# Five PSUM banks for jobs and another order of one attention period

## What was changed

The jobs get five banks in the place of four. The scores get three in the place of four: units a0 and a1 share the third, units b0 to b2 share the first two. In a period, Aa0 stands with Aa1 behind K3. The statistics of ln1 come behind K3 and its norm behind the scores of b1. Tb0 comes right behind o and the statistics of ln2, and the norm of ln2 before K4; R of b1 goes behind K4. Ab0 goes behind the scores of b2. R of b2 goes before the job a, and q before aT, with v last.

```diff
--- before.py
+++ after.py
@@ -107,35 +107,35 @@
         o += job(t - 1, "x3T")
     if nxt:
         o += rest(t + 1, "a1") + job(t + 1, "Ta0")
-    o += job(t, "v2_0") + score(t, "b0")
-    if nxt:
-        o += both(t + 1, "Aa0")
-    o += both(t, "K2")
-    if pre:
-        o += [("stat", "ln1", t + 2)]
+    o += job(t, "v2_0") + score(t, "b0") + both(t, "K2")
     if nxt:
         o += job(t + 1, "Ta1")
     o += rest(t, "b0") + both(t, "K3")
     if pre:
+        o += [("stat", "ln1", t + 2)]
+    if nxt:
+        o += both(t + 1, "Aa0", "Aa1")
+    o += job(t, "v2_1") + score(t, "b1")
+    if pre:
         o += [("norm", "ln1", t + 2)]
     if nxt:
-        o += both(t + 1, "Aa1")
-    o += job(t, "v2_1") + score(t, "b1")
+        o += job(t + 1, "o") + [("stat", "ln2", t + 1)]
+    o += job(t, "Tb0")
     if nxt:
-        o += job(t + 1, "o") + norm(t + 1, "ln2")
-    o += rest(t, "b1") + job(t, "Tb0") + both(t, "K4", "Ab0")
+        o += [("norm", "ln2", t + 1)]
+    o += both(t, "K4") + rest(t, "b1") + job(t, "v2_2")
     if nxt:
         o += job(t + 1, "x2T")
-    o += job(t, "v2_2") + score(t, "b2") + job(t, "Tb1")
+    o += score(t, "b2") + both(t, "Ab0") + job(t, "Tb1") + rest(t, "b2")
     if nxt:
         o += job(t + 1, "a")
     else:
         o += job(t, "gl0")
-    o += rest(t, "b2") + both(t, "Ab1")
+    o += both(t, "Ab1")
     if pre:
-        o += job(t + 2, "xT", "k") + job(t, "Tb2") + job(t + 1, "aT") + job(t + 2, "v") + both(t, "Ab2") + job(t + 2, "q")
+        o += job(t + 2, "xT", "k") + job(t, "Tb2") + job(t + 2, "q") + job(t + 1, "aT") + both(t, "Ab2") + job(t + 2, "v")
     elif nxt:
-        o += job(t, "g00", "Tb2") + job(t + 1, "aT") + job(t, "g01") + both(t, "Ab2") + job(t, "g02")
+        o += job(t, "g00", "Tb2", "g01") + job(t + 1, "aT") + both(t, "Ab2") + job(t, "g02")
     else:
         o += job(t, "u00", "Tb2", "gt0") + [("exps", 0, t)] + job(t, "u01") + both(t, "Ab2") + job(t, "u02") + [("top", 0, t)]
     o += job(t, "o2") + [("stat", "ln3", t)]
@@ -159,7 +159,7 @@
 
 
 STEPS = first_steps() + [s for t in range(NT) for s in period(t)] + last_steps(NT - 1)
-JB = 4
+JB = 5
 NTH = {kind: {(n, t): c for c, (n, t) in enumerate((n, t) for k, n, t in STEPS if k == kind)} for kind in ("job", "S")}
 UNITS = list(NTH["S"])
 NJOBS, NUNITS = len(NTH["job"]), len(UNITS)
@@ -167,7 +167,7 @@
 
 def score_banks(name):
 
-    return range(int(name[1]), int(name[1]) + 1) if name[0] == "a" else range(2 - 2 * (int(name[1]) % 2), 4 - 2 * (int(name[1]) % 2))
+    return range(2, 3) if name[0] == "a" else range(2)
 
 
 def build(nc, x, ctxT, consts, wqT, wkvT, woutT, waT, lnw, mw, qrT, wvbT, woT,
@@ -280,11 +280,11 @@
         ident, mask = cst[:, C_ID:C_ID + P], cst[:, C_MASK:C_MASK + SQ]
         eps5, eps6 = cst[:, C_EPS5:C_EPS5 + 1], cst[:, C_EPS6:C_EPS6 + 1]
 
-        s_all = hold.enter_context(nc.psum_tensor("s_all", [P, 4, 512], fp32))
+        s_all = hold.enter_context(nc.psum_tensor("s_all", [P, 3, 512], fp32))
         job_bank = [hold.enter_context(nc.psum_tensor(f"job_bank{k}", [P, 512], fp32)) for k in range(JB)]
-        slots_bank = s_all[:, 3]
+        slots_bank = s_all[:, 2]
         gu_bank, turn_bank, eo_bank = [s_all[:, k] for k in range(2)], job_bank[0:2], job_bank[2:4]
-        last_bank = [s_all[:, 2], slots_bank, *turn_bank, *gu_bank, *eo_bank]
+        last_bank = [job_bank[4], slots_bank, *turn_bank, *gu_bank, *eo_bank]
 
 
         PER = {}
```

## The program it belongs to

```python
x = x + xattn(layernorm(x), ctx)        # 16 heads of 32; causal, so of 1601 context rows only 64 count
x = x + attn(layernorm(x))              # q_c = rms(x @ q_a.T) (192), k_latent = rms(..) (128), k_rope (64)
                                        # 20 heads: scores of 192 + 64 columns, causal softmax, v of 64, o_w
x = x + moe(layernorm(x))               # softmax over 64 experts, top 6, silu(g) * u @ down; one shared expert
# softmax(s) = exp(s - max(s)) / sum(exp(s - max(s)))
```

## Where the time went without the edit

| what | us |
|---|---|
| median of 3 runs | 931.53 (930.85 to 933.08) |
| the profiled execution, its own time | 930.52 |
| its span in the trace | 928.7 |
| TensorE busy | 826.6 (89%) |
| VectorE busy | 391.5 (42%) |
| ScalarE busy | 253.0 (27%) |
| GpSimd busy | 256.5 (28%) |

### Profiler output for the unedited kernel

One profiled execution on the slowest core, in us unless ns is written; L12 is line 12 of the kernel. 1 busy time (PEld: TensorE's weight loads), 2 busy tenths in 40 slices (PEclk: granted clock), 3 DMA queues, 4 the chain that ended last, 5 costly groups with the idle time before them and its releaser, 6 DMA issues.

```text
span 928.7 us, 15410 instructions
## 1 busy us (share of the span) xinstructions
PE 826.6 (89%) x6176; PEld 581.5 (63%) x6176; DVE 391.5 (42%) x877; ACT 253.0 (27%) x462; POOL 256.5 (28%) x221
## 2 busy tenths in 40 slices
PE   5898999989898898999999997989898998899892
PEld 4675665666666665664644565767676766677761
DVE  2465462745637365452557632322222222222234
ACT  2345252442524335233312011212121121122110
POOL 2201212120021211100003423444454454454440
PEclk9999999999999999999999998999999999999997
DMA  9560000000000000210005148999999999999858
GB/s 345 214 237 3 12 2 1 13 1 13 2 1 13 1 13 1 85 36 1 12 1 195 66 164 290 291 306 310 322 277 301 288 283 301 292 301 302 238 75 282
DMA packets 33526, 136.78 MB, mean 147 GB/s; under 512 B 5172, under 2 KB 6708, under 8 KB 29376
## 3 DMA queue, kind: packets, MB, share of 16 engines
q1 hardware_dynamic: 19280, 106.94, 31.4%
q0 software_dynamic: 14192, 29.08, 15.2%
HBM read 114.53 MB, written 25.69 MB: 151 GB/s over the span
## 4 chain that ended last, share of the span: by engine, by line
PE 42%; DMA 27%; issue 14%; DVE 10%; POOL 3%; ACT 3%; SPq 0%; POOLq 0%; DVEq 0%; ACTq 0%
DMA sums<-arena 22%; PE job_bank L932 7%; PE job_bank L967 4%; DMA arena<-x3n_rows,arena 4%; PE job_bank L903 3%; PE job_bank L908 3%; PE job_bank L975 2%; PE s_all L1104 2%; PE job_bank L926 2%; PE job_bank L1010 2%; PE job_bank L1034 2%; PE s_all L1059 2%; DVE mx L675 2%; DVE arena L672 2%; POOL sums L495 1%
## 5 line engine op out<-in xcount | busy, mean ns | idle before, releaser
L1104 PE MATMUL s_all<-arena 128*128 128x128 f32 x1536 | 186.6, 279 | 0.4 <-ACT arena L596 0.4
L1104 PEld LDWEIGHTS s_all<-arena 128*128 128x128 f32 x1536 | 181.3, 196 | 1.1 <-issue 1.1
L495 POOL DMA_INDIRECT sums<-arena x63 | 99.9, 1586 | 170.2 <-DVE arena L827 137.0
L457 POOL TENSOR_TENSOR arena<-arena,rden 128x512 f32<-128x512 f32 (+1 forms) x40 | 38.3, 957 | 375.7 <-DVE rden L681 375.7
L817 DVE TENSOR_TENSOR arena<-arena,s_all 64x256 f32<-64x256 f32 x64 | 22.8, 356 | 220.7 <-ACT arena L606 220.7
L526 ACT COPY arena<-job_bank 128x512 f32<-128x512 f32 (+3 forms) x146 | 72.5, 505 | 119.0 <-PE job_bank L903 27.6
L596 ACT COPY arena<-job_bank 128x512 f32<-128x512 f32 x64 | 37.4, 586 | 177.4 <-PE job_bank L1091 177.4
L635 DVE COPY arena<-job_bank 128x384 f32<-128x384 f32 (+4 forms) x120 | 67.2, 566 | 37.3 <-PE job_bank L1034 22.2
L486 POOL DMA_INDIRECT arena<-x3n_rows,arena x64 | 67.3, 1051 | 43.8 <-issue 36.2
L1091 PEld LDWEIGHTS job_bank<-cst,arena 128*128 128x128 f32 x256 | 29.8, 142 | 76.6 <-DMA arena<-x3n_rows,arena 49.0
L1091 PE MATMUL job_bank<-cst,arena 128*128 128x128 f32 x256 | 40.3, 281 | 35.8 <-DMA arena<-x3n_rows,arena 34.0
(11 more groups left out here) (126 smaller groups left out, 1061.4 us busy)
## 6 DMA issues: line engine op xcount, KB each, us to landing
arena<-experts_w SPq DMA_DIRECT2D x32, 2304.0 KB, 10.6
arena<-mw SPq DMA_DIRECT2D x5, 960.0 KB, 15.6
arena<-woT SPq DMA_DIRECT2D x1, 2560.0 KB, 11.1
sums<-arena SPq DMA_DIRECT2D x10, 256.0 KB, 10.0
x3n_rows<-arena SPq DMA_DIRECT2D x9, 256.0 KB, 2.0
sums<-x_all SPq DMA_DIRECT2D x2, 1024.0 KB, 10.7
arena<-sums SPq DMA_DIRECT2D x2, 1024.0 KB, 6.2
x_all<-sums SPq DMA_DIRECT2D x8, 256.0 KB, 5.7
```

The costliest lines, as they stand in the source:

```text
L495: nc.gpsimd.indirect_dma_start(sums[e % 2], bass.IndirectOffsetOnAxis(row_of[:, e:e + 1], 0), eo[:, e % G], None, compute_op=ALU.add).then ...
L1104: last = mm(gu_bank[r % 2][:, m * P:(m + 1) * P], w[:, k, m], gxT[:, r % 2, k * P:(k + 1) * P], start=k == 0, stop=k == KD - 1)
```

## Measured

Faster: a run takes 3.4% less time than it did.

| | kernel before | changed kernel |
|---|---|---|
| median, first comparison | 931.19 us (924.29 to 933.08) | 898.51 us (896.52 to 900.99) |
| ratio, 95% interval | | 0.9663 (0.9606 to 0.972) |
| median, second comparison | 926.57 us (920.82 to 931.17) | 902.26 us (899.7 to 908.23) |
| ratio, 95% interval | | 0.9721 (0.9657 to 0.9784) |
| profiled execution, span in the trace | 930.52 us, 928.7 us | 897.13 us, 895.3 us |

Faster by 32.7 us in the first comparison, by 24.3 us in the second. A run more than 1.5% above the fastest of its kernel counts as slow and is left out of the ratios; there is one, of 942.8 us, with the banks alone.

The account below looks back on a forecast made before the run. TensorE was taken to set the pace, its waits being what can be saved: 3.5 us x 6 full periods = 21 us, plus about 2.4 us for the last tiles, so 931.5 - 23.4 = 908 us, range 901 to 919.

Parts of the forecast that it names:

- The wait of the first product for v2: In each attention period, 1.20 us waiting for K1x's bank, which ScalarE has just copied; goes with five banks.
- the 0.15 us left to the scores: The next scores after v2's first product still need K1x, so 0.15 us of waiting stays.
- The wait of Ab0: 1.67 us for VectorE's copy of Tb0; goes, with over 4 us of products now between Tb0 and Ab0.
- The wait of k for the bank of "a": 2.00 us until a's normalisation ends; k runs at once, the wait moves to Tb2 with 0.8 us left.
- one clause of the forecast: Tb2's sum now precedes a's chain on VectorE; no size of its own given.
- The strongest way to the other side: Shared score banks and Aa1's bank make TensorE wait 4 us or more a period, ending at 933 us; slower, chance 0.04.
- six full periods: In attention, waits of 4.87 us a period fall to about 1.0; with the allowance, 3.5 us x 6 = 21 us.
- the two last tiles: Their Ab0 waits, about 2 x 1.2 = 2.4 us, go as well.
- The 0.4 us set aside for small new waits: Allowance of 0.4 us a period, taken off the gain of each full period.

Follow-up runs that it names:

- the banks alone: Five job banks and three shared score banks with the old order of the period, against the kernel before; 934.65 us, ratio 0.9997.

## Looking back

### Why the prediction was wrong: right waits, too small a sum, and a range without the scatter

The main cause of the gain is that TensorE stopped waiting in attention for PSUM banks and for copies of other engines. From 60 to 500 us its waits fell from 33.4 us to 7.7 us, and a full period at full clock from 54.5 to 50.6 us. The two parts of the change need each other: five banks with the old order took 934.65 us (ratio to before 0.9997), the new order with four banks 922.15 us (0.988), both together 898.51 us (0.9663) and, measured again, 902.26 us (0.9721).

**The wait of the first product for v2 goes with the fifth bank: right.** It was 0.9 us in most periods, 1.2 in one, and is gone. Of the 0.15 us left to the scores behind it, one period shows 0.2.

**The wait of Ab0, the first score unit's product with the values, goes with the order: right.** It was 1.7 us and is gone. With five banks, the early sum of the third score unit and otherwise the old order it stayed at 1.7 us, and the kernel took 911.76 us (0.982).

**The wait of k for the bank of "a" shrinks and moves to Tb2, the turn of the third unit's probabilities: right.** It was to fall from 2.0 to 0.8 us and fell to 1.1. That the third unit's softmax sum precedes a's chain on VectorE was one clause of the forecast, and it carries more than the clause said. With that sum alone put back behind a's chain the kernel took 915.37 us (0.9816): Tb2 then waits 2.4 us, and the early start of k is worth nothing, because the next job in TensorE's order waits until the same moment.

**The strongest way to the other side, waits for the shared score banks and for Aa1's bank: it did not come.** No product of the changed kernel waits for either. The second half of its mechanism is real with four banks: there v2_1 waits 1.1 us a period for the bank that ScalarE empties late.

**The sum failed: it was too small in two terms and had none for the clock.** The forecast was 23.4 us: 3.5 us for each of six full periods, and 2.4 us for the two last tiles. Measured were 32.7 us and, in the second comparison, 24.3 us. The two profiled executions differ by 33.4 us (928.7 to 895.3). "Without dips" is by the second trace of the kernel before, which has none in attention:

| term | forecast, us | measured, us |
|---|---|---|
| five full periods without dips, 273.15 to 253.24 | 5 x 3.5 = 17.5 | 19.9 |
| the periods of the last two tiles, 56.88 to 53.78 and 48.01 to 46.50 | 2.4 | 4.6 |
| the sixth, here from the first scores to the first o2, 77.73 to 74.87 | 3.5 | 2.9 |
| start of the execution, up to the first scores, 20.45 to 18.44 | none | 2.0 |
| clock dips of the first trace in the five periods | none | 2.8 |
| routing and experts | none | 1.2 |

1. A full period gained 4.0 us where 3.5 were forecast. The 0.4 us set aside for small new waits never came. The rest nearly cancels: waits of 0.2 to 0.4 us a period before the T jobs had been left out and went too, v2's wait was taken at its longest, and 1.1 us were left where 1.0 was expected. For the last two tiles only Ab0's wait was counted, at 1.2 us each, but it was 1.7 us in both, and the first of them had also v2_0's 0.9 us and 0.5 us before the T jobs. These two terms were 4.6 us too small.
2. There was no term for the clock. In the kernel before, a stretch at 0.50, the 1.2 GHz level, begins about 2 us after the wait of k ended; against the same periods of the second trace the two dips cost 1.5 and 1.2 us. The two traces of the changed kernel have none in attention, and there no wait of these periods is over 1.1 us.

The change itself, without the dips, the start and the experts, is 19.9 + 4.6 + 2.9 and 0.2 in the routing: 27.6 us. By this estimate the first median would have been 931.2 - 27.6 = 903.6 us, inside the range. The other 5.1 us, which took it below, are the start, the experts and the dips. The first two scatter from one execution to the next with the same work in them, and that they fell on this side was luck; whether the changed kernel is spared the dips by its shorter waits is not settled.

**The range took no account of scatter.** From the first o2 to the first expert both traces of the changed kernel took 423.40 us, equal to the hundredth. The experts' stage, with the same instructions, took 379.66 and 383.02 us before, 378.59 and 387.33 us after. The start scatters by 2.4 us with either kernel: the first scores began at 20.45 and 18.05 us before, at 18.44 and 20.79 us after, and from there to the first o2 it took 77.73 and 77.74, and 74.87 and 74.88 us. Most of it is one group of 32 products, here in the two traces of the kernel before:

```profile
14.43 5.34 PE L903 MATMUL job_bank<-arena 128*128 128x128 f32 x32 [0.77 <-ACT arena L526]
13.57 3.81 PE L903 MATMUL job_bank<-arena 128*128 128x128 f32 x32 [0.77 <-ACT arena L526]
```

So the first comparison gives 32.7 us of gain and the second 24.3 us, 902.26 against 926.57 us, inside the range. From the first o2 to the first expert, without dips, the time went from 448.09 us (before, second trace) to 423.40 us: 24.7 us are of the change itself there, where the forecast had 17.5 + 2.4 = 19.9.

**What the clock adds to a wait is shown only in part.** Five banks with the old order had 5 us less waiting than before and the same time. Its trace, of the slowest of its ten runs, has eight dips in attention; its nine other runs had a mean clock of 0.970 to 0.981, against 0.976 to 0.987 of the kernel before. In all traces together there are 16 dips between 85 and 520 us, and each begins at the end of a wait of 1.67 to 2.43 us or up to 1.8 us behind it. The closest pair is the changed kernel and the same with the third unit's sum put back: the longest wait of a period goes from 1.1 to 2.4 us, the dips from none in two traces to two. On dips the page "TensorE: Matmul & The Clock Gate" of the Trainium skill, section "A second HAM failure mode: psum-queue depth-cycling", says that in a bf16 kernel which cycles through PSUM banks, TensorE idles briefly between groups of products so often that its clock swings between its two levels. The two levels are here too, in fp32, and before each dip stood one such wait. What stays open is why a wait of 2.0 us brings one in some periods and not in others, as in the kernel before, with 2 and 0 in its two traces.

### What to carry to other kernels

A wait for a buffer is worth what the next item in the same engine's order can use. Before adding a bank, follow the work behind the freed one and see what it waits for: here it was a 0.6 us sum on another engine, and until it came earlier the bank won nothing. Count the waits of the last, shorter rounds one by one instead of scaling them. And take two traces of the kernel before, where a stage that the change leaves alone scatters by more than the range you mean to give.

### What the runs showed of the hardware

A pause of TensorE of 1.7 to 2.4 us was in some periods followed by a few us at a granted clock of 0.50. Where the same period can be compared with and without the dip, it took 1.2 to 1.6 us longer, so that a wait could cost nearly twice its length. In the traces with no wait over 1.1 us in these periods it did not happen once in attention. The counts in attention from 85 us on, dips from stretches of 5 us:

| kernel | longest wait in a full period, us | waits over 1.5 us | dips |
|---|---|---|---|
| before, two traces | 2.0 | 13 and 13 | 2 and 0 |
| five banks, old order (slowest run) | 2.4 | 13 | 8 |
| new order, four banks | 2.0 | 6 | 2 |
| changed, but the third unit's sum late | 2.4 | 6 | 2 |
| five banks, old order, early sum | 1.7 | 7 | 2 |
| changed, two traces | 1.1 | 0 and 0 | 0 and 0 |

The clearest view of one is in the changed kernel with the sum put back, where the 32 products of q (L903) behind a wait took 5.37 us, against 3.74 us in the changed kernel:

```profile
193.27 0.41 PE L938 MATMUL job_bank<-cst,arena 128*128 128x128 f32 x2 [2.43 <-POOL arena L457]
193.51 5.37 PE L903 MATMUL job_bank<-arena 128*128 128x128 f32 x32
```
